# Moving a half of the sums, one tile's first products and the staging of weights in an adapter kernel

## The edit

Five edits. EARLY goes from 3 to 1: SyncE issues one staged chunk, then waits for the first group's rows, issues the second, and waits for the second group's rows ahead of all others. ScalarE's copies of chunks 1, 2 and 3 stand later in its list. The second half of group 2's sum and clip follows the low part of H 1 of the carried group on VectorE. Tile 13's first down product and transpose stand right behind the second hidden block of the last group's second network, ahead of down product D 8. A small filler product on TensorE behind the weight transposes is gone.

```diff
-EARLY = 3
+EARLY = 1
...
             half_part("X", 0)
-            chunks(1, 2)
             half_part("Y", 0)
             half_part("X", 1)
             half_part("Y", 1)
             half_part("X", 2)
+            chunks(1, 2)
             half_part("X", 3)
             attention_part("S", 0)
-            chunks(2, 4)
             half_part("Y", 2)
+            chunks(2, 3)
             half_part("Y", 3)
             attention_part("Z", 0)
             attention_part("S", 1)
+            chunks(3, 4)
             attention_part("B", 0)
             attention_part("Z", 1)
...
-                    share = size // sum_parts(g)
-                    for part_n in range(sum_parts(g)):
...
+                    for part_n in range(1 if step == "F" else sum_parts(g)):
+                        group_sums(step, part_n, g)
+
+            def group_sums(step, part_n, g):
+
+                first, size = GROUPS[g]
+                share = size // sum_parts(g)
+                rows = slice(part_n * share, (part_n + 1) * share)
+                cols = slice(first + part_n * share, first + (part_n + 1) * share)
+                if step == "F":
+                    for vb in range(VB):
+                        dve.scalar_tensor_tensor(cms[:, vb, rows], result_banks(g, HB)[vb][:, rows],
+                                                 bias[:, MB2 + vb:MB2 + vb + 1], xT[:, vb, cols], ALU.add, ALU.add)\
+                            .then_inc(mod_summed, 1)
+                if step == "E" or sum_parts(g) > 1:
+                    for vb in range(VB):
+                        dve.wait_ge(mod_summed, summed(g) + VB * part_n + vb + 1)
+                        dve.tensor_scalar(xT[:, vb, cols], cms[:, vb, rows], 0.0, 1.0, ALU.max, ALU.min)\
+                            .then_inc(x1_ready, 1)
...
+                if g in CARRIED and step == ("H", 1):
+                    for part_n in range(1, sum_parts(g - 1)):
+                        group_sums("F", part_n, g - 1)
...
-            def keep_busy(n, columns=P):
+
+            def keep_busy(n):
...
-                    pe.matmul(bank[6][:, 0:columns], ident[:, :], ident[:, 0:columns], start=True, stop=True)
+                    pe.matmul(bank[6][:, 0:P], ident[:, :], ident[:, :], start=True, stop=True)
...
             turn_weights(2)
-            keep_busy(1, P // 2)
             pe.wait_ge(onehot_ready, 1)
...
-                if g == NM - 1 and step == ("D", HB):
+                if g == NM - 1 and step == ("Hb", HB + 1):
 
                     pe.wait_ge(cms_copied, VB * NM)
                     pe.wait_ge(first_w_in, 16)
```

## The computation

```python
# x: 64 batches of 32 rows of 256; H = 1024
q, k, v = x @ Wq, x @ Wk, x @ Wv
attn_out = softmax(q @ k.T / 16) @ v @ Wp + bp          # per batch of 32 rows
cms_out  = gelu(attn_out @ cW1 + cb1) @ cW2 + cb2 + one_hot(code)
modifier = gelu(concat(attn_out, cms_out) @ mW1 + mb1) @ mW2 + mb2
x = clip(x + cms_out + modifier, 0, 1)
for layer in range(3):                                   # weights chosen by each batch's role (3 roles)
    h = gelu(x @ W_down[role] + b_down[role])            # 256 -> 128
    u = h @ W_up[role] + b_up[role]                      # 128 -> 256
    x = layernorm(x + u) * gamma[role] + beta[role]
```

## Baseline

| what | before |
| --- | --- |
| median of 3 runs | 358.73 us (358.24 to 359.33) |
| profiled execution, its own time | 357.94 us |
| its span | 356.1 us |
| TensorE matmul busy | 344.6 us (97%) |
| VectorE busy | 203.1 us (57%) |
| ScalarE busy | 169.1 us (47%) |
| GpSimd busy | 60.5 us (17%) |
| HBM traffic over the span | 135 GB/s |

### Its profile

How to read it: one execution, slowest core, us unless ns; L and a number is a source line. 1 busy time by engine, 2 the same in 40 slices (tenths; PEclk the granted TensorE clock), 3 DMA queues, 4 the chain that set the end, 5 groups by cost and what they waited for, 6 DMA issues and landing times.

```text
span 356.1 us, 6659 instructions
## 1 busy us (share of the span) xinstructions
PE 344.6 (97%) x2248; PEld 285.8 (80%) x2248; DVE 203.1 (57%) x490; ACT 169.1 (47%) x338; POOL 60.5 (17%) x94
## 2 busy tenths in 40 slices
PE   7899999999999999999999999999999999999994
PEld 6687678787788888888876777877899999999962
DVE  5066365441452875466554766453689777554584
ACT  3556685463553563545245455353355454534421
POOL 2700220000040110011310111013222125100131
PEclk9999999999999999999999999999999999999998
DMA  6674899186020241300185796403847542287001
GB/s 218 196 237 125 204 110 157 21 204 135 2 59 0 73 125 47 115 31 15 23 290 124 237 286 224 139 31 97 231 118 200 156 121 87 74 289 318 16 2 45
DMA packets 30646, 46.14 MB, mean 130 GB/s; under 512 B 4779, under 2 KB 15348, under 8 KB 30612
## 3 DMA queue, kind: packets, MB, share of 16 engines
q1 hardware_dynamic: 28852, 41.72, 42.5%
q0 software_dynamic: 1392, 3.80, 3.9%
q10 hardware_dynamic: 368, 0.20, 0.2%
HBM read 43.60 MB, written 4.48 MB: 135 GB/s over the span
## 4 chain that ended last, share of the span: by engine, by line
PE 87%; DVE 3%; ACT 3%; issue 2%; POOL 2%; DMA 1%; POOLq 0%; DVEq 0%
PE bank L325 12%; PE bank L327 12%; PE bank L326 12%; PE bank L1421 9%; PE bank L1426 8%; PE bank L1422 7%; PE bank L1465 4%; PE bank L1444 4%; PE bank L1327 2%; PE bank L1345 2%; PE bank L1496 2%; PE bank L1285 2%; PE bank L1533 1%; ACT h_hi L793 1%; DMA xr<-in_x,row_idx 1%
## 5 line engine op out<-in xcount | busy, mean ns | idle before, releaser
L789 ACT ACTIVATE h_full<-bank,bias 128x512 f32<-128x512 f32 (+1 forms) x80 | 48.1, 602 | 110.5 <-PE bank L327 100.9
L1026 DVE TENSOR_TENSOR h_lo<-h_full,h_hi 128x512 fp32r<-128x512 f32 (+1 forms) x80 | 46.7, 585 | 64.2 <-ACT h_hi L793 61.7
L709 POOL TENSOR_TENSOR rstd<-moments,minus_half 128x1 f32<-128x1 f32 x39 | 23.9, 614 | 169.8 <-DVE moments L1087 169.7
L793 ACT ACTIVATE h_hi<-h_full 128x512 fp32r<-128x512 f32 (+1 forms) x80 | 43.7, 546 | 2.5
L1079 DVE TENSOR_TENSOR window_y<-bank,window_x 128x256 f32<-128x256 f32 x39 | 16.5, 423 | 38.9 <-PE bank L1444 29.0
L1421 PE MATMUL bank<-h_hi,m_hi 128*128 128x512 f32 (+1 forms) x80 | 30.3, 387 | 0.4 <-ACT h_hi L793 0.3
L1421 PE MATMUL bank<-h_hi,c_hi 128*128 128x512 f32 (+1 forms) x80 | 30.4, 388 | 0.1
L325 PE MATMUL bank<-at_hi,c_hi 128*128 128x512 f32 (+1 forms) x80 | 29.4, 367 | 0.0
L325 PE MATMUL bank<-at_hi,m_hi 128*128 128x512 f32 (+1 forms) x80 | 29.3, 366 | 0.0
L327 PE MATMUL bank<-at_lo,c_hi 128*128 128x512 f32 (+1 forms) x80 | 27.8, 348 | 0.0
L327 PE MATMUL bank<-at_lo,m_hi 128*128 128x512 f32 (+1 forms) x80 | 27.8, 348 | 0.0
(11 more groups left out here) (226 smaller groups left out, 734.9 us busy)
## 6 DMA issues: line engine op xcount, KB each, us to landing
adapter_w<-packed_w SPq DMA_DIRECT2D x48, 256.5 KB, 3.6
adapter_rows<-packed_rows SPq DMA_DIRECT2D x36, 256.0 KB, 4.7
mixed_w<-packed_w SPq DMA_DIRECT2D x12, 256.5 KB, 4.5
stage<-in_L_cond_mW SPq DMA_DIRECT2D x6, 512.0 KB, 4.6
stage<-in_L_cond_cW SPq DMA_DIRECT2D x4, 512.0 KB, 5.5
last_w<-packed_w SPq DMA_DIRECT2D x2, 769.5 KB, 6.4
up_bias<-in_L_cond_b_up SPq DMA_DIRECT2D x12, 128.0 KB, 6.0
adapter_rows<-packed_rows SPq DMA_DIRECT2D x24, 64.0 KB
```

Source lines behind the costliest of these rows:

```text
L709: pool.tensor_tensor(slot.rstd[:, :], slot.moments[:, 1:2], minus_half[:, :], ALU.pow)\
L789: act.activation(h_full[:, n % 2, rows], bank[n % 2][:, rows], ACT.Gelu, bias=bias[:, b:b + 1])\
L793: act.activation(h_hi[:, n % 2, rows], h_full[:, n % 2, rows], ACT.Copy).then_inc(h_hi_ready, 1)
L1026: dve.tensor_tensor(h_lo[:, n % 2, rows], h_full[:, n % 2, rows], h_hi[:, n % 2, rows].bitcast(F32), ALU.subtract).then_inc(h_lo_ready, 1)
```

## A guess before measuring

TensorE, busy 344.6 of 356.1 us, was taken as the bound. The terms 358.73 - 0.28 - 0.30 - 0.25 + 0.05 were given as 357.85 us; with a little possibly on top, 357.8 us was expected, between 356.9 and 359.1.

## On the chip

Change in run time: -0.37%.

| | before | after |
| --- | --- | --- |
| median, 20 executions each, same chips | 358.62 us (357.08 to 362.32) | 357.54 us (356.01 to 358.69) |
| ratio after to before | | 0.9963, 95% interval 0.9945 to 0.9981 |
| profiled execution, its own time | 357.94 us | 356.56 us |
| its span | 356.1 us | 354.8 us |

The kernel is faster, by 1.08 us between the medians and by 0.19% to 0.55% by the interval. The slowest executions came down most: 3.6 us, where the fastest came down 1.1 us. A ratio leaves out executions more than 1.5% above the fastest of their kernel (none of these 40), and it is not the quotient of the medians, which is 0.9970 here.

The account below looks back on a forecast made before the run.

Parts of the forecast that it names:

- the 0.20 us booked for the start: Kernel start: removing the filler product gives back about 0.25 us, ScalarE's moved copies cost about 0.05 us.
- the two stalls, put at 0.58 us: TensorE's waits at group 2's sums and before tile 13's down products: closing them gains 0.28 us and 0.30 us.
- The sums, forecast at 0.28 us: Group 2's hand-over: with the second half behind the low part, TensorE no longer idles before its product; minus 0.28 us.
- Tile 13, forecast at 0.30 us: Near 317.80 us: tile 13's down products, moved ahead, fill TensorE's wait for the high part; minus 0.30 us.
- The filler, forecast at 0.25 us: Start, from 7.09 us: dropping TensorE's 0.53 us filler lets the folding products run sooner; about 0.25 us back.
- ScalarE's moved copies, forecast as a cost of 0.05 us: Start: chunk 1's copy moves into ScalarE's 0.95 us idle ahead of tile half X 3, just fitting; costs about 0.05 us.
- Rows meet less traffic, but TensorE was hardly waiting for them.: Start: the rows meet less traffic, but TensorE hardly waited for them; no gain of its own in the sum.
- The strongest way to the other side: Start: late chunks stall ScalarE's in-order queue ahead of attention's copies; TensorE waits some 1.5 us, giving 359.4 us.

## Review

### Why the prediction was right, and where its terms were off

**Where the gain came from.** The main cause is two stalls of TensorE that the change closed. In the two profiled executions TensorE ended 1.38 us earlier: 0.54 us by the first stall (TensorE waited for a low part that VectorE made only after group 2's sums), 0.57 us by the second (TensorE waited for a high part ahead of down product D 8, with tile 13's products at hand), 0.24 us by a GpSimd operation that the change did not touch, and nearly nothing by the start. With the sums and tile 13 changed and the start left as it was, the kernel took 0.9967 of the time before (0.9940 to 0.9994), and the whole change measured 0.9963 (0.9945 to 0.9981). The timings agree with this but do not single it out. The start changed alone measured 0.9965 (0.9930 to 0.9999), the sums alone 0.9952 (0.9912 to 0.9993) and tile 13 alone 0.9954 (0.9917 to 0.9992); taken at these values the three would add up to 1.3%, against 0.4% for the whole. It is the rows of the traces that show the two stalls.

**The number, and luck.** The forecast was 357.8 us and the median 357.54 us; from the 358.73 us that it started from, that is a gain of 0.93 us forecast and 1.19 us measured (1.08 us from the median of all 20). The forecast's terms were added up wrongly: 358.73 - 0.28 - 0.30 - 0.25 + 0.05 is 357.95 us, not 357.85, and the sum of the gains is 0.78 us, not 0.9. That slip moved the number towards the measured one. So did the 0.20 us booked for the start, whose part in the median is not shown, while the two stalls, put at 0.58 us, were worth 0.83 to 1.11 us. So the nearness is in part luck. The forecast took no change and a gain over 0.3% as nearly equal; the ratio of 0.9963 lies just beyond that 0.3%, while its interval reaches to either side.

**The sums, forecast at 0.28 us.** The prediction said that the second half of group 2's sums kept VectorE from a low part for which TensorE waited. That was so. For the profiled execution from which it was read, the term was too small, since it took the idle figure of a row for the whole stall. Measured from start to start, tile 8's down product to its transposes took 1.16 us in all six traces with the sums moved. In the four without, it took 1.70, 1.71, 1.42 and 1.42 us. The difference goes with a GpSimd power operation ahead of VectorE's work, which took 0.86 us in the first two and 0.57 us in the other two. The moved half takes away 0.26 us in one case and 0.54 us in the other, and with them the stall's dependence on GpSimd: with the sums moved, the stretch took 1.16 us beside 0.57 us and beside 0.86 us alike. The moved half was not wanted soon elsewhere: TensorE's rows stayed as far ahead from 261 to 308 us.

**Tile 13, forecast at 0.30 us.** The mechanism was right: the products filled a wait for a high part. The same misreading made it too small. The stretch took 1.98 or 1.99 us in four traces with the old place and 1.49 or 1.50 us in six with the new: 0.49 us. Another 0.08 us came from the product right behind it, so that TensorE's rows gained 0.57 us, all kept to the end.

**The filler, forecast at 0.25 us.** Without it the eight TensorE products that fold the weights began at 7.54 us instead of 7.79. In the two profiled executions only 0.13 us of that was left when they had ended, because the same eight products took 2.98 us instead of 2.87. Over all ten traces these products took from 1.99 to 3.27 us with nothing changed in them (1.99 to 3.27 us with the filler, 1.99 to 3.03 us without), while the granted clock stood at 1.00 in every one. So 0.25 us here is within what chance does, and the term is not shown.

**ScalarE's moved copies, forecast as a cost of 0.05 us.** They cost nothing. Chunk 1's copy ran from 20.70 to 21.76 us and the next tile half's copy began at 21.77, with the transposes it needs just done.

**"Rows meet less traffic, but TensorE was hardly waiting for them."** This step, on what the rows meet when fewer chunks are issued ahead of them, failed. It nearly held for the one profiled execution, in which the rows kept TensorE 0.17 us (0.34 us from the product ahead instead of 0.17 us), and was taken for the kernel. Of five traces with three chunks ahead of the rows, two had TensorE idle for the rows, by 1.65 and 1.18 us, and the granted clock fell to a mean of 0.79 over 12 to 20 us behind it. Their first product of the large networks began at 36.14 and 35.43 us; in the other three it began at 32.70 to 33.67 us. Of four traces with one chunk ahead, the longest such wait was 0.20 us, and that product began at 32.39 to 33.06 us. With five chunks ahead it began at 36.97 us, the wait was 2.36 us, and the kernel took 1.0122 of the time before. The DMA engines were busy with the chunks: between 8 and 12 us of the kernel before, its DMA traffic was this,

```profile
DMA packets 733, 1.22 MB, mean 305 GB/s; under 512 B 56, under 2 KB 562, under 8 KB 733
```

and in the changed kernel this:

```profile
DMA packets 113, 0.32 MB, mean 80 GB/s; under 512 B 35, under 2 KB 35, under 8 KB 113
```

The Trainium skill (DMA: Bandwidth & Descriptors, "Issuing engines are not separate DMA queues") says that DMAs from SyncE, ScalarE and GpSimd share the same 16 DMA engines and interleave. The runs agree: the second of GpSimd's first two gathers was in flight for 2.63 us behind one of SyncE's chunks with the staging alone changed, and for 5.96 us with five.

**Why that failed step did not spoil the sum.** A quick start was more than paid back. In five of the ten traces the granted clock fell near 60 us (near 65 us in the one with five chunks, whose rows ran 3.6 us late), and each time it cost about 1.6 us. Four of the five were the traces with TensorE 0.67 to 0.98 us ahead at 33 us; of the other five, none was more than 0.31 us ahead. Behind that place, at 66 us, the four traces with one chunk ahead of the rows ran from 0.31 us ahead of the trace of before to 0.87 us behind it, and the five with three chunks from level with it to 2.80 us behind it. This speaks for the staging, but part of it is chance: the two quickest starts were quick before TensorE touched the rows, by 1.99 us instead of 2.87 us for the products that fold the weights.

With the staging changed alone the ratio is 0.9984 (0.9957 to 1.0011), so its part in the median is not shown. Nor is it shown that it cuts the slow executions. With the whole start or the staging changed alone none of 24 executions was above 359.60 us, while in the same two comparisons the kernel before was above 360 us in 14 of the 48 that the ratios count. But with only the sums and tile 13 changed, and three chunks ahead as before, none of 12 executions was above 359.00 us either.

**The strongest way to the other side** was a stall of ScalarE, in order, for chunks that came late. It did not happen: in the profile of the changed kernel ScalarE's copies of the chunks showed no wait for a transfer, and none of TensorE's waits in the start grew.

### What to carry to other kernels

The idle time that a profile gives ahead of a matmul counts from a modelled end, and in both stalls here it was less than what was lost. Take the distance from start to start, subtract the usual pace, and look at the rows right behind as well; here 0.28 us and 0.30 us of idle time stood for 0.44 us and 0.46 us at the waiting product, and for 0.54 us and 0.57 us in all. A transfer that lands just in time in one profiled execution is not off the path: take a second profile before writing it off. Here one execution began its large networks at 33.37 us and another, of the same start, at 36.14 us. For parts worth 0.1% to 0.2% each, matched rows of two traces tell more than timings whose intervals are 0.5% to 0.8% wide, as those of the single parts were. Add up the terms of a forecast twice.

### What the runs showed that was not expected

- TensorE's granted clock fell near 60 us in five of ten traces although TensorE was busy all the time. In the changed kernel's second profile the products of 512 columns then followed every 0.43 us instead of every 0.23 us:

```profile
60.40 0.63 PE L1431 MATMUL bank<-h_hi,c_lo 128*128 128x512 f32 x1
60.83 0.63 PE L1430 MATMUL bank<-h_hi,c_hi 128*128 128x512 f32 x1
61.25 0.63 PE L1431 MATMUL bank<-h_hi,c_lo 128*128 128x512 f32 x1
```

  The granted clock was 0.50 from 60 to 62 us there and 1.00 in the trace before: the lower of its two levels, 1.2 GHz. What triggers it was not tried.
- The eight products that fold the weights took 1.99 us in two traces and 2.24 to 3.27 us in the eight others, with a granted clock of 1.00 over 7.6 to 11.2 us in all ten. Why is open; it moved TensorE's start by more than the removed filler did.
- GpSimd's power operation on 128 x 1 values took either about 0.57 or about 0.86 us, for the same form at the same place in different executions. Where VectorE waits for it this went with TensorE's rows moving by 0.24 to 0.28 us.
- A load of adapter weights for a tile of mixed roles made TensorE wait 1.58, 0.95 and 0.47 us at 213 to 217 us in three of ten traces. In the others the profile names no such wait.
